# A mixture of experts unrolled into the attention's program, its tiles taken 7 to 0, and x loaded two tiles earlier

## The chip, the cores and the metric

One core of a Trainium2 chip runs the kernel. The metric is the device time of one execution in microseconds (us). The runs shown of the kernel before took 2547.36, 2548.16 and 2548.80 us, median 2548.16.

TensorE (PE) multiplies and writes PSUM, which has eight banks of 512 f32 columns; VectorE (DVE), ScalarE (ACT) and GpSimd (POOL) compute; SyncE (SP) issues all of this kernel's DMAs. Each engine runs its own instructions in order and waits on semaphores; an instruction that waits holds back everything behind it on its engine.

## The reference, cut to what matters

Four residual blocks on x of 4096 rows by 256, each behind a layer norm:

```
x = x + attention(ln(x))          # 16 heads of 16, causal, softmax
x = x + experts(ln(x))            # 8 experts 256x256, the 2 best gates, softmax over them
x = x + landmark_attention(ln(x)) # 64 landmarks (rows idx of ln(x)), inverse of their kernel
x = x + ln(x) @ sign(weight).T
```

The experts are all computed, and the gates that were not picked are zero. For the gate, the logits' ranks decide. The third block needs the transposed ln(x) of all rows and the 64 landmark rows, so it can begin only when the second is done with all.

## The kernel before, in words

All work goes by tiles of T = 512 rows (NT = 8), each of SUB = 4 parts of 128 rows. build (line 1700) calls setup, attend, mix and nystrom one after the other.

**attend** (line 457) is one block. Each engine walks the same list `order` and picks its own items. The list is `project_order()` (line 311), then `attend_order()` (line 363).

- The projection. For tile i: "load" (x to one of two slots x_a, SP, line 561), "stats" and "apply" (layer norm, DVE, lines 99 and 116, with POOL's power between), "turn" (two transposes by PE, L654, copied by ACT), four "q" items (queries and keys, PE L633, in banks 0 and 1), two "v" items (L643), "rest" (each product split in three bf16 parts by ACT, DVE L794, ACT, POOL L843), and "store" (SP writes the parts to DRAM and loads tile i's queries, keys and values back in the layout that the attention needs: six, six and one DMAs). From the third tile on, three maxima units stand behind each step. The list has ("load", i + 2) as the first item of tile i, so behind ("store", i - 1, 1).
- The attention. Four groups of four heads. The tiles of the groups are gone through as 0..7, 7..0, 0..7, 7..0 (ORDER, 32 tiles n = 0 to 31; the last eight are tiles 7 to 0 of the last group). "m" and "d" are the matmuls for the row maxima (L667, and L678 with L680 on the diagonal), which DVE reduces (L807, L810); they rotate over the four banks 4 to 7. "t" turns a tile's maxima into rows (L687), which DVE copies and SP sends to the queries. "s" are scores (L704) in three banks 0 to 2, whose exponential ACT takes (L764); "a" are the weighted sums with four heads side by side (L719) in bank 3, with ACT's copy to ob (L769) at a tile's end and SP's store of it (L543). A planner with costs for each engine wrote this order. The maxima run ahead of the scores, and the last of them ends while tile n = 28 begins; 149 scores are left then. POOL cuts the diagonal probabilities (L849).
- kb0, vb0 hold the keys and values of the groups 0 and 2; kb1, vb1 those of 1 and 3.

**mix** (line 868) has a block for loading: eight DMAs fetch the weight sums of all tiles to inv_den (128 rows), SP loads the weights (w_out, eight w_e, e_bias), DVE takes one reciprocal (L909) and SP writes it to DRAM. Then come ten steps, each a block of its own that ends in a barrier of all engines (L1109): step(-1), step(0), a hardware loop of step(i) for i = 1 to 6, step(7), step(8). A step does up to three things at once:

- start tile i + 1: SP loads den_c, o_c (two DMAs each, L932, L933) and x_c (L934); POOL multiplies o_c by den_c (L1085, two); PE projects (L942, "out"), DVE adds x and takes the statistics, POOL and ACT normalize (L131), PE transposes (L139, "turn") and ACT copies; logits (L949); DVE ranks and picks; rows (L956); biases (L962); DVE adds.
- the experts of tile i: 16 units, each of two experts for one part of 128 rows (L979, four matmul instructions), in three banks; DVE adds both with their gates (L1036, L1040).
- finish tile i - 1: statistics (L1046, L1049), normalizing, transposes (L139), copy to xn3t (L1098), and the landmark rows by a product with a one-hot matrix (L968).

The parts of "start" stand behind fixed units: "out" behind unit 4, "add" 5, "turn" 8, logits 9, ranks 10, pick 11, rows 13, biases 14. "Finish" is behind units 0, 1 and 5. At the beginning of each step, copies bring xt, x and the gates over from their "next" tiles (L1093, L1076, L1026).

**nystrom**, behind all, is not touched.

Of the kernel before, what the change touches and what calls it, by code (L numbers as in the profile page):

```python
# [27 lines left out]
P = 128  # L28
N = 4096
# [38 lines left out]
LOOP_SEMS = 72  # L68
# [243 lines left out]
def project_order():  # L312
# [10 lines left out]
    order = [("load", 0), ("load", 1), ("stats", 0), ("apply", 0), ("turn", 0, 0), ("turn", 0, 1), ("stats", 1), ("apply", 1)]  # L323
# [14 lines left out]
    for i in range(NT):  # L338
        if i + 2 < NT:
            order.append(("load", i + 2))  # L340
# [115 lines left out]

def attend(nc, io, k, ps, scr):
# [3 lines left out]
             "scores", "probs", "cut", "summed", "max_ps", "max_used", "neg_max", "turned", "out_sb", "dve", "ones", "ones_b", "mask"]  # L461
    order = project_order() + attend_order()
# [11 lines left out]
    with ExitStack() as ctx:  # L474
# [6 lines left out]
        kb = [sb("kb0", [P, G, N], BF16)]  # L481
        vb = [sb("vb0", [P, N // P, G * 2 * DH])]
        qb = sb("qb", [P, QSLOTS, G, T], BF16)
# [7 lines left out]

        with ExitStack() as early:
            eb = lambda n, shape, dt=F32: early.enter_context(nc.sbuf_tensor(n, shape, dt))
            x, xn, xt = eb("x_a", [P, 2, SUB, D]), eb("xn_a", [P, SUB, D]), eb("xt_a", [P, 2, DC, T])
            rest = eb("rest", [P, 4, T])
            w = eb("w_qkv", [P, 3, DC, D])
            qkp = eb("part", [P, 2, 2, 3, DC, T], BF16)
            v = eb("v_a", [P, 2, SUB, H, 2 * DH])
        pb = sb("pb", [P, PSLOTS, G, T])
        kb.append(sb("kb1", [P, G, N], BF16))  # L500
        vb.append(sb("vb1", [P, N // P, G * 2 * DH]))
        ob = sb("ob", [P, OSLOTS, T])
# [5 lines left out]
        with nc.Block() as block:  # L508
            @block.sync
            def _(sp):  # L510
# [56 lines left out]
                for st in order:  # L567
                    n = st[1]
                    if st[0] == "load":
# [37 lines left out]
            def _(pe):  # L607
# [13 lines left out]
                for st in order:  # L621
                    n = st[1]
                    if st[0] == "q":
# [100 lines left out]
            def _(act):  # L724
                for st in order:
                    n = st[1]
                    if st[0] == "q":
# [44 lines left out]
            def _(dve):  # L772
# [3 lines left out]
                ch.link(dve.memset(mx[:, :, :, 0, 1], MASKED))  # L776
                for u in order:
                    n = u[1]
                    if u[0] == "stats":
# [50 lines left out]
            def _(pool):  # L830
# [4 lines left out]
                pool.wait_ge(wsem["ones"], 1)  # L835
                for st in order:
                    if st[0] == "stats":
# [7 lines left out]
                for i, q in enumerate(CUT):  # L845
                    n, c = CHUNKS[q]
                    pool.wait_ge(sem["probs"], G * (q + 1))
                    part = pb[:, q % PSLOTS, :, query_offset(n, c):query_offset(n, c) + P]
                    pool.affine_select(out=part, in_=part, pattern=[[0, G], [1, P]], compare_op=ALU.is_ge, fill=0.0,  # L849
                                       base=0, channel_multiplier=-1).then_inc(sem["cut"], 1)  # L850
                    pool.wait_ge(sem["cut"], i + 1)
        nc.all_engine_barrier(sems_to_clear=cleared(sem))

# [3 lines left out]

FINISH_NORM, FINISH_HOT, FINISH_TURN, START_OUT, START_ADD, START_TURN, START_GATE, START_PICK, START_ROWS, START_BIAS = 0, 1, 5, 4, 5, 8, 10, 11, 13, 14


def mix(nc, io, k, ps, scr):
    XP, TP, EP, LP = 0, 2, 4, 7
    EBANKS = 3
    UNITS = SUB * E // 2
# [832 lines left out]
def build(nc, io, out, stages=("attend", "mix", "nystrom")):  # L1700
# [6 lines left out]
    with ExitStack() as ctx:  # L1707
# [26 lines left out]
        if "attend" in stages:  # L1734
            attend(nc, io, k, ps, scr)
# [33 lines left out]
```

## Time and profile before

| | |
|---|---|
| median of the runs | 2548.16 us |
| the profiled execution | 2544.62 us |
| its span, first to last instruction | 2542.9 us |
| PE busy | 2349.5 us (92%) |
| DVE busy | 1898.4 us (75%) |
| ACT busy | 1442.8 us (57%) |
| POOL busy | 281.9 us (11%) |
| granted clock of TensorE, mean | 0.957 |
| projection | to 222 us |
| attention's end | 1728.3 us |
| first and last expert matmul | 1791.65 and 2149.8 us |

A row of the timeline has the start in us, the duration, engine, line, operation, output and inputs, shapes and how many instructions it merges; in brackets stands how long the engine was idle before, and what ended that. The clock 1.00 is 2.4 GHz, 0.50 is 1.2 GHz; a value between is a mean over both. A busy PE may still be one that works at the lower level.

### The profile page before, as it was taken

The page shows a single profiled execution, that of the slowest core. Times are in us where ns is not written, and L with a number is a line of the kernel's source. Part 1 is how long each engine was busy: PE and PEld are TensorE (multiplying, and loading weights), DVE is VectorE, ACT ScalarE, POOL GpSimd, SP SyncE. Part 2 cuts the span into 40 slices and gives each one's busy share as a digit, 9 for nine tenths or more (in the row PEclk, how much of TensorE's full clock was granted, in tenths as well). Part 3 has the DMA queues.
Part 4 walks back from the last instruction along what each step waited for, and adds up shares of the span by engine and source line. Part 5 has one row for each costly group of instructions (what it writes and reads, how often), then busy time and mean ns, then how long its engine had stood idle before and what let it go on. Part 6 is the DMA issues. An engine that isn't in the chain of part 4 may idle for free. (4 is left out here: it accounts for less than half of the span.)

```text
span 2542.9 us, 37820 instructions
## 1 busy us (share of the span) xinstructions
PE 2349.5 (92%) x13660; PEld 1025.6 (40%) x13660; DVE 1898.4 (75%) x4142; ACT 1442.8 (57%) x2852; POOL 281.9 (11%) x406
## 2 busy tenths in 40 slices
PE   5779999999999999999999999983899888899898
PEld 3442333333333433333333333322444444566455
DVE  4678898888888889998888988601455555788675
ACT  2333777777777776777777777771111111576553
POOL 3221000000000001000000000001011110000453
PEclk8887999999999999999999999996899999999999
DMA  4562210001101103110000000002110100000001
GB/s 143 175 191 77 58 40 27 10 11 32 32 7 33 37 22 94 33 32 11 2 10 12 6 5 5 6 9 79 35 40 25 49 25 1 1 2 1 1 26 42
DMA packets 93678, 91.89 MB, mean 36 GB/s; under 512 B 10416, under 2 KB 80960, under 8 KB 93504
## 3 DMA queue, kind: packets, MB, share of 16 engines
q1 hardware_dynamic: 93504, 89.62, 11.6%
q8 instruction: 103, 1.69, 0.3%
q14 instruction: 71, 0.58, 0.1%
HBM read 55.37 MB, written 33.82 MB: 35 GB/s over the span
## 5 line engine op out<-in xcount | busy, mean ns | idle before, releaser
L807 DVE TENSOR_REDUCE mx<-ps 128x1 f32<-128x512 f32 (+3 forms) x2176 | 1234.4, 635 | 148.5 <-PE ps L667 145.9
L764 ACT ACTIVATE pb<-ps 128x512 f32<-128x512 f32 (+3 forms) x2304 | 1086.7, 587 | 433.5 <-PE ps L704 431.3
L704 PE MATMUL ps<-qb,kb 98*128 98x512 bf16 (+3 forms) x2304 | 797.8, 364 | 12.1 <-ACT pb L764 5.0
L667 PE MATMUL ps<-kb,qb 96*128 96x512 bf16 (+3 forms) x2176 | 753.0, 367 | 28.6 <-DVE mx L807 27.9
L719 PE MATMUL ps<-pb,vb 128*32 128x512 f32 (+2 forms) x4608 | 515.7, 565 | 0.8 <-POOL pb L849 0.8
L704 PEld LDWEIGHTS ps<-qb,kb 98*128 98x128 bf16 x2304 | 218.5, 97 | 391.0 <-ACT pb L764 226.7
L667 PEld LDWEIGHTS ps<-kb,qb 96*128 96x128 bf16 x2176 | 207.5, 98 | 353.3 <-DVE mx L807 202.3
L979 PE MATMUL ps<-w_e,xt_c 128*128 128x512 f32 x512 | 242.8, 623 | 21.9 <-ACT xt_c L1093 21.9
L849 POOL TENSOR_SCALAR_AFFINE_SELECT pb<-pb 128x512 f32<-128x512 f32 x128 | 81.2, 634 | 1452.9 <-ACT pb L764 1452.9
L719 PEld LDWEIGHTS ps<-pb,vb 128*32 128x32 f32 x4608 | 120.5, 109 | 236.2 <-issue 138.1
L979 PEld LDWEIGHTS ps<-w_e,xt_c 128*128 128x128 f32 x512 | 98.1, 199 | 139.5 <-issue 108.4
L1036 DVE SCALAR_TENSOR_TENSOR x_c<-ps,gate,x_c 128x256 f32<-128x256 f32 x120 | 57.7, 481 | 114.2 <-PE ps L979 113.7
L1452 DVE SCALAR_TENSOR_TENSOR w_inv<-col_inv,sc_inv,w_inv 128x64 f32<-128x64 f32 x512 | 106.1, 280 | 2.3
L810 DVE TENSOR_REDUCE mx<-ps 128x4 f32<-128x512 f32 x128 | 88.1, 688 | 11.5 <-PE ps L680 10.0
L633 PE MATMUL ps<-xt_a,w_qkv 128*128 128x512 f32 x128 | 70.1, 678 | 9.9 <-DVE rest L794 9.1
L909 DVE RECIPROCAL inv_den<-inv_den 128x512 f32<-128x512 f32 x1 | 3.4, 3353 | 98.8 <-DMA inv_den<-attn_sums 98.8
L131 ACT ACTIVATE xn_c<-x_next,off_c,rstd_c 128x256 f32<-128x256 f32 x32 | 16.6, 589 | 92.6 <-POOL off_c L124 92.6
L1254 PE MATMUL ps<-la,area 97*128 97x256 f32 x256 | 65.9, 403 | 1.3 <-ACT area L1581 1.3
L942 PE MATMUL ps<-w_out,o_c 128*128 128x256 f32 x128 | 37.3, 456 | 27.7 <-POOL o_c L1085 27.7
L131 ACT ACTIVATE fn_c<-x,foff_c,frstd_c 128x256 f32 (+1 forms) x32 | 16.6, 589 | 74.4 <-POOL foff_c L124 74.4
L1466 DVE RECIPROCAL area<-area 128x512 f32<-128x512 f32 x16 | 53.7, 3353 | 0.6
L1254 PEld LDWEIGHTS ps<-la,area 97*128 97x128 f32 x256 | 48.4, 199 | 7.2 <-ACT area L1581 1.5
(257 smaller groups left out, 1857.8 us busy)
## 6 DMA issues: line engine op xcount, KB each, us to landing
qb<-q_parts SPq DMA_DIRECT2D x192, 64.0 KB, 2.6
kb<-k_parts SPq DMA_DIRECT2D x192, 64.0 KB, 2.8
v_ones<-v_a SPq DMA_DIRECT2D x8, 1024.0 KB, 5.6
vb<-v_ones SPq DMA_DIRECT2D x32, 256.0 KB, 3.4
attn_sums<-ob SPq DMA_DIRECT2D x32, 256.0 KB, 2.2
q_parts<-part SPq DMA_DIRECT2D x24, 256.0 KB, 4.5
k_parts<-part SPq DMA_DIRECT2D x24, 256.0 KB, 2.7
x_a<-in_L_attn_x SPq DMA_DIRECT2D x8, 512.0 KB, 4.5
```

Source lines behind the costliest of these rows:

```text
L633: mm = pe.matmul(ps[:, o % 2, :], w[:, a, ic, c * P:(c + 1) * P], xt[:, i % 2, ic, :], start=(ic == 0), stop=(ic == DC - 1))
L667: pe.matmul(ps[:, bank, 0:wide], qb[0:KROWS, n % QSLOTS, j, s * P:(s + 1) * P], kb[g % 2][0:KROWS, j, b * T:b * T + wide], start=True, sto ...
L704: pe.matmul(ps[:, u % SSLOTS, o:T], kb[g % 2][0:SROWS, j, c * P:(c + 1) * P], qb[0:SROWS, n % QSLOTS, j, o:T], start=True, stop=True).then ...
L719: mm = pe.matmul(ps[32 * j:32 * j + 32, AV, o:T], vb[g % 2][:, c, 32 * j:32 * j + 32], pb[:, q % PSLOTS, j, o:T], start=(c == 0), stop=(q ...
L764: act.activation(pb[:, q % PSLOTS, j, o:T], ps[:, u % SSLOTS, o:T], ACT.Exp).then_inc(sem["probs"], 1)
L807: dve.tensor_reduce(mx[:, n % 2, j, s, at:at + 1], ps[:, bank, 0:wide], AX, ALU.max).then_inc(sem["max_used"], 1)
L810: dve.tensor_reduce(mx[:, n % 2, :, s, 0], ps[:, bank, :].rearrange("p (j n) -> p j n", j=G), AX, ALU.max).then_inc(sem["max_used"], 1)
L849: pool.affine_select(out=part, in_=part, pattern=[[0, G], [1, P]], compare_op=ALU.is_ge, fill=0.0, base=0, channel_multiplier=-1).then_inc ...
L979: mm = pe.matmul(ps[:, EP + n % EBANKS, :], xt[:, c, s * P:(s + 1) * P], we[:, c, e:e + 2, :].rearrange("p e n -> p (e n)"), start=(c == 0 ...
L1036: ch.link(dve.scalar_tensor_tensor(out=x1[:, s, :], in0=bank[:, 0:D], scalar=gate[:, s, e:e + 1], in1=(x1n if n == 0 else x1)[:, s, :], op ...
L1254: mm = pe.matmul(ps[:, slot(("D", i, s)) + g // 2, (g % 2) * D:(g % 2 + 1) * D], ak[i % 2][0:LROWS, g, s * P:(s + 1) * P], laf[0:LROWS, g] ...
L1452: ins = dve.scalar_tensor_tensor(out=w[:, j, :], in0=col[:], scalar=sc[:, j:j + 1], in1=w[:, j, :], op0=ALU.mult, op1=ALU.add)
```

## The change

- The mixture's steps become items ("mix", kind, p) of the attention's order, so that there is one block and no loop: p is the place in MIX_ORDER, which is the tiles 7 to 0. The work of a tile is the same, but its x1, xt and gates have two slots each, so the copies at a step's start go.
- The reciprocal of the weight sums is taken tile by tile: "den" loads 16 rows by 512 columns, DVE takes the reciprocal. "in" writes it to DRAM, waits for that, and loads den_c, o_c and x_c; POOL multiplies.
- Places in the order: the weights behind the last sums of n = 23, "den" of p = 0 behind those of n = 25, "in" of p = 0 behind n = 27, "den" of p = 1 behind n = 29. The rest of "start" for p = 0 stands between the scores behind the last maximum: "out" behind the third of them, "add" the 9th, "turn" the 29th, logits the 37th, ranks the 41st, pick the 45th, rows the 57th, biases the 65th. It uses banks 4 to 7.
- Behind the attention follow for p = 0 to 8: "in" of p + 1, the units of p with "start" of p + 1 and "finish" of p - 1 at the places of before, and "den" of p + 2 behind unit 1.
- In the projection, x of tile i + 4 is asked for behind "apply" of tile i + 2, ahead of ("store", i, 1); those of tiles 2 and 3 in front.
- POOL's cuts of the diagonal take their place in the order of the scores. The buffers in SBUF are laid out anew: the mixture's lie where kb0, vb0 and the queries lie, x2 and xn3t where pb and kb1 lie.

```diff
-LOOP_SEMS = 72
+LOOP_SEMS = 106
-    order = [("load", 0), ("load", 1), ("stats", 0), ("apply", 0), ("turn", 0, 0), ("turn", 0, 1), ("stats", 1), ("apply", 1)]
+    order = [("load", 0), ("load", 1), ("stats", 0), ("apply", 0), ("load", 2), ("turn", 0, 0), ("turn", 0, 1), ("stats", 1), ("apply", 1), ("load", 3)]
     for i in range(NT):
-        if i + 2 < NT:
-            order.append(("load", i + 2))
         step(("q", i, 0))
...
             order.append(("apply", i + 2))
+            if i + 4 < NT:
+                order.append(("load", i + 4))
         step(("v", i, 1), ("rest", i, 3), ("store", i, 1))
...
+def mix_order():
+    order = []
+    for p in range(NT + 1):
+        more = p + 1 < NT
+        if more:
+            order.append(("mix", "in", p + 1))
+        for n in range(UNITS):
+            if p < NT:
+                order.append(("mix", "e", p, n))
+            if p and n == FINISH_NORM:
+                order.append(("mix", "fnorm", p - 1))
+            if p and n == FINISH_HOT:
+                order.append(("mix", "hot", p - 1))
+            if p and n == FINISH_TURN:
+                order.append(("mix", "fturn", p - 1))
+            if p + 2 < NT and n == FINISH_HOT:
+                order.append(("mix", "den", p + 2))
+            for at, kind in ((START_OUT, "out"), (START_ADD, "add"), (START_TURN, "turn"), (START_TURN + 1, "logits"), (START_GATE, "ranks"),
+                             (START_PICK, "pick"), (START_ROWS, "rows"), (START_ROWS + 1, "bias")):
+                if more and n == at:
+                    order.append(("mix", kind, p + 1))
+    return order
...
+def with_mix(order):
+    last = {n: order.index(("a", n, SUB * (t + 1) - 1)) for n, t in enumerate(ORDER)}
+    first = len(ORDER) - NT
+    ends = max(i for i, st in enumerate(order) if st[0] in ("m", "t", DIAGONAL))
+    put = {last[first - 1]: [("mix", "weights")], last[first + 1]: [("mix", "den", 0)], last[first + 3]: [("mix", "in", 0)],
+           last[first + 5]: [("mix", "den", 1)]}
+    scores = [i for i, st in enumerate(order) if st[0] == "s" and i > ends]
+    for item, at in zip(start_items(0), (2, 8, 28, 36, 40, 44, 56, 64)):
+        put.setdefault(scores[at], []).append(item)
+    return [x for i, st in enumerate(order) for x in [st] + put.get(i, [])] + mix_order()
...
+        elif kind == "den":
+            i = MIX_ORDER[p]
+            for n in (i, 2 * NT - 1 - i, 2 * NT + i, 4 * NT - 1 - i):
+                sp.wait_ge(stored[n % OSLOTS], 16 * (n // OSLOTS + 1))
+            if p:
+                sp.wait_ge(sem["r_out"], 16 * p)
+            sp.dma_start(self.inv[:], scr.o.rearrange("(h r) n -> r h n", h=H)[DH][:, i * T:(i + 1) * T]).then_inc(sem["d_in"], 16)
+        elif kind == "in":
+            i = MIX_ORDER[p]
+            sp.wait_ge(sem["inv"], p + 1)
+            sp.dma_start(scr.r[i], self.inv[:]).then_inc(sem["r_out"], 16)
+            sp.wait_ge(sem["r_out"], 16 * (p + 1))
+            if p:
+                sp.wait_ge(sem["o_ps"], SUB * p)
+                sp.wait_ge(sem["m_var"], SUB * p)
...
+            for c in range(DC):
+                sp.dma_start(self.den[:, c], bc(rv[i, c], 1, [H // DC, DH, T])).then_inc(sem["den_in"], 16)
+                sp.dma_start(self.o[:, c], ov[i, 0, c]).then_inc(sem["o_in"], 16)
+            sp.dma_start(self.x[:], io["L0_attn_x"].rearrange("o (i s p) d -> (o i) p s d", s=SUB, p=P)[i]).then_inc(sem["xc_in"], 16)
...
+        if kind == "out":
+            if p == 0:
+                pe.wait_ge(self.wsem["in_"], 16 * (E + 2))
+            else:
+                pe.wait_ge(sem["biased"], SUB * p)
+            if p == 1:
+                pe.wait_ge(sem["out_sb"], len(ORDER))
+            pe.wait_ge(sem["on"], DC * (p + 1))
...
+        if kind == "den":
+            if p == 0:
+                dve.memset(self.hot[:], 0.0).then_inc(self.wsem["zero"], 1)
+            dve.wait_ge(sem["d_in"], 16 * (p + 1))
+            dve.reciprocal(self.inv[:], self.inv[:]).then_inc(sem["inv"], 1)
...
+    order = with_mix(project_order() + attend_order())
...
-        step(-1, start=True, experts=False, finish=False)
-        step(0, start=True, experts=True, finish=False)
-        with nc.Fori(1, NT - 1) as i:
-            step(i, start=True, experts=True, finish=True)
-        step(NT - 1, start=False, experts=True, finish=True)
-        step(NT, start=False, experts=False, finish=True)
```

## Rows read from the trace of the kernel before

In a row of windows stand the stretch, its length, then the busy us (and instructions) of PE, PE's weight loads, DVE, ACT and POOL, the granted clock, the DMA share and GB/s.

**Rows 1.** Windows by stage: attention, its tail, the bridge, the mixture.
```profile
222.00:1516.00 1294.00, 1291.67 (x8320) 478.98 (x8321) 1153.39 (x2053) 943.20 (x1993) 65.36 (x103) 1.00 0.09 26
1640.00:1728.30 88.30, 76.92 (x450) 20.66 (x449) 0.00 (x0) 65.28 (x151) 10.15 (x16) 0.96 0.03 10
1728.30:1791.60 63.30, 18.04 (x54) 12.63 (x54) 11.89 (x31) 4.93 (x10) 4.60 (x7) 0.56 0.24 75
1791.60:2149.80 358.20, 324.55 (x988) 167.53 (x988) 194.98 (x528) 59.35 (x116) 47.43 (x78) 0.95 0.10 31
```

**Rows 2.** Waits of DVE, 30 to 222 us: total, times, longest.
```profile
DVE st_a L99 <- DMA x_a<-in_L_attn_x: 39.9, 5, 13.0
```

**Rows 3.** Timeline of DVE in the projection.
```profile
60.38 1.41 DVE L99 BATCH_NORM_STATS2 st_a<-x_a 128x6 f32<-128x256 f32 x4 [12.99 <-DMA x_a<-in_L_attn_x]
...
67.29 0.69 DVE L810 TENSOR_REDUCE mx<-ps 128x4 f32<-128x512 f32 x1 [0.74 <-PE ps L680]
...
161.97 0.68 DVE L794 SCALAR_TENSOR_TENSOR rest<-ps,part 128x512 f32<-128x512 f32 x1
...
175.87 0.68 DVE L794 SCALAR_TENSOR_TENSOR rest<-ps,part 128x512 f32<-128x512 f32 x1
```

**Rows 4.** Timeline of SP's issues; last row: KB each, median us to landing.
```profile
52.13 2.77 SPq L533 DMA_DIRECT2D kb<-k_parts  x6
...
55.49 0.44 SPq L561 DMA_DIRECT2D x_a<-in_L_attn_x  x1
...
kb<-k_parts SPq DMA_DIRECT2D x192, 64.0 KB, 2.8
```

**Rows 5.** Timelines around n = 25's end, one landing, the reciprocal, a narrow cast.
```profile
1518.11 0.63 ACT L769 ACTIVATE ob<-ps 128x512 f32<-128x512 f32 x1
...
1519.06 0.38 PE L667 MATMUL ps<-kb,qb 96*128 96x512 bf16 x1
...
inv_den<-attn_sums SPq DMA_DIRECT2D x8, 32.0 KB, 1.8
...
1738.45 3.35 DVE L909 RECIPROCAL inv_den<-inv_den 128x512 f32<-128x512 f32 x1 [98.83 <-DMA inv_den<-attn_sums]
...
1638.94 0.68 DVE L825 CAST cr<-ps 8x512 bf16<-8x512 f32 x1 [0.72 <-PE ps L687]
```

**Rows 6.** Attention's tail: timeline, a landing, one period's window.
```profile
1633.69 0.60 ACT L769 ACTIVATE ob<-ps 128x512 f32<-128x512 f32 x1
...
1638.79 0.82 PE L704 MATMUL ps<-qb,kb 98*128 98x512 bf16 x3
...
attn_sums<-ob SPq DMA_DIRECT2D x32, 256.0 KB, 2.2
...
1649.15:1654.36 5.21, 4.55 (x25) 1.10 (x24) 0.00 (x0) 4.02 (x8) 0.00 (x0) 1.00 0.01 3
```

**Rows 7.** Timeline: "out" of step(-1); a tile's inputs from issue to product.
```profile
1761.23 6.38 PE L942 MATMUL ps<-w_out,o_c 128*128 128x256 f32 x16 [17.99 <-POOL o_c L1085]
...
1791.16 0.62 SPq L932 DMA_DIRECT2D den_c<-weight_sums_inverse  x1
...
1800.10 2.49 POOL L1085 TENSOR_TENSOR o_c<-o_c,den_c 128x512 f32<-128x512 f32 x2 [8.09 <-DMA o_c<-attn_sums]
```

**Rows 8.** Timeline of PE in the loop of the mixture, tiles 1 and 2.
```profile
1856.19 1.88 PE L979 MATMUL ps<-w_e,xt_c 128*128 128x512 f32 x4
1857.91 1.04 PE L139 MATMUL ps<-ident,fn_c 128*128 128x128 f32 x8
...
1860.75 5.42 PE L979 MATMUL ps<-w_e,xt_c 128*128 128x512 f32 x12
...
1882.07 1.98 PE L979 MATMUL ps<-w_e,xt_c 128*128 128x512 f32 x4
1886.85 11.87 PE L979 MATMUL ps<-w_e,xt_c 128*128 128x512 f32 x20 [2.79 <-ACT xt_c L1093]
1898.55 3.62 PE L942 MATMUL ps<-w_out,o_c 128*128 128x256 f32 x16
```

More of the change, by code:

```diff
@@ L454, in attend_order @@
     return order
+FINISH_NORM, FINISH_HOT, FINISH_TURN, START_OUT, START_ADD, START_TURN, START_GATE, START_PICK, START_ROWS, START_BIAS = 0, 1, 5, 4, 5, 8, 10, 11, 13, 14
+MIX_ORDER = [ORDER[n] for n in range(len(ORDER) - NT, len(ORDER))]
+UNITS = SUB * E // 2
+EBANKS = 3
+EP, LP = 4, 7
+MIX_NAMES = ["d_in", "inv", "r_out", "den_in", "o_in", "xc_in", "m_dve", "m_pool", "on", "o_ps", "m_var", "m_rstd", "off", "m_xn",
+             "tn_ps", "tn", "gl_ps", "expo", "expd", "gate", "gt_ps", "gt", "bias_ps", "biased", "e_ps", "e_used", "f_var", "f_rstd",
+             "f_off", "f_xn", "f_ps", "f_out", "hot", "l_ps"]
@@ new lines, in start_items @@
+def start_items(p):
+    return [("mix", x, p) for x in ("out", "add", "turn", "logits", "ranks", "pick", "rows", "bias")]
+def mix_order():
[20 more added lines that the diff above has]
+    return order
@@ L490, in attend @@
         onesb = sb("onesb", [SROWS - KROWS, T], BF16)
[L492 to L502, printed above, removed]
+        lx = sb("lx", [M, D])
+        high_ctx, low_ctx = ctx.enter_context(ExitStack()), ctx.enter_context(ExitStack())
+        high = [high_ctx.enter_context(nc.sbuf_tensor(n, shape, F32)) for n, shape in
+                (("x1_d", [P, SUB, D]), ("xt_d", [P, DC, T]), ("fn_c", [P, SUB, D]))]
+        high_ctx.close()
+        qb = sb("qb", [P, QSLOTS, G, T], BF16)
+        mixer = Mix(io, k, ps, scr, sem, msem, lambda n, shape: low_ctx.enter_context(nc.sbuf_tensor(n, shape, F32)), high)
+        low_ctx.close()
+        kb = [sb("kb0", [P, G, N], BF16), k.kb1]
+        vb = [sb("vb0", [P, N // P, G * 2 * DH]), vb1]
         def uses(n, slots):
@@ L568, in _ @@
                     n = st[1]
-                    if st[0] == "load":
+                    if st[0] == "mix":
+                        mixer.sync(sp, st, stored)
+                    elif st[0] == "load":
                         load_x(n)
@@ L622, in _ @@
                     n = st[1]
+                    if st[0] == "mix":
+                        mixer.tensor(pe, st)
+                        continue
                     if st[0] == "q":
@@ L844, in _ @@
                         pool.wait_ge(sem["p3"], 4 * i + o + 1)
[L845 to L851, printed above, removed]
@@ L1697, with build @@
     pass
-def build(nc, io, out, stages=("attend", "mix", "nystrom")):
+def build(nc, io, out, stages=("attend", "nystrom")):
     scr = Names()
```

468 lines of the change are left out of this document (227 added, 241 removed).

## The prediction

> **What bounds the kernel now.** I first read the table of windows, one line for each stage [rows 1]. For 1294 us of attention PE is busy all the time at a granted clock of 1.00, so nothing is to be won there unless the order on PE changes. The last 88.3 us of the attention hold no maxima: DVE does nothing, and ACT's exponentials and PE take turns. Then come 63.3 us in which PE works 18.0 at a clock of 0.56, and the mixture, 358.2 us with PE busy 324.6. Next the list of waits of DVE: in the projection it stood still for 39.9 us in five waits for a tile of x [rows 2]. Last the timelines of SP, POOL and PE around each edge. Three things are touched: the projection, the attention's tail with the bridge behind it, and the mixture's loop. The landmark stage behind them keeps its 393 us.
>
> **Projection.** SP issued x of tile 3 at 55.49, behind the stores and 13 loads of tile 0 (the last group of six began at 52.13), and DVE's statistics waited for it [rows 3, 4]. The change asks for x two tiles earlier, ahead of those. It costs SP nothing new, eight loads stay eight; the new wait, SP for "apply" of tile i+2 before ("store", i, 1), holds back little, because that store waits for products made after it. All 39.9 us go. What is late next: (a) tile 0's keys. The first reduction of a maximum stood at 67.29 [rows 3]; less the 13.0 of the first wait, 54.3, but the keys are issued from 52.13 for 2.77 and land 2.8 later, at 57.7 [rows 4]: 3.4 us lost. (b) PE and DVE themselves. From the last "rest" of tile 5 to that of tile 6, where no x is waited for, 13.9 us passed (175.87 less 161.97) [rows 3], without statistics and apply (3.2 us of DVE). I take 39.9 less 3.4, **36.5 us off**. Bounds: 9.6 (only the first wait less the keys) and 41 (all of it, and a faster clock).
>
> **The reciprocal for tile 7 (index 0), among the maxima.** It stands on DVE behind the last sums of tile n = 25. Their copy to ob began at 1518.11 and took 0.63; SP then issues the store (0.3) and the row load (0.6), which lands 1.8 later, at 1521.5 [rows 5]. The reciprocal of 512 columns took 3.35 on 128 partitions [rows 5]; the new one has 16. No row shows 16, but a cast of 8 partitions by 512 took 0.68 [rows 5], no less for few partitions than the 0.69 or so of full ones, so I take 3.35, with 0 as the other end. DVE is free at 1524.8 and the first bank 0.5 later, 1525.3. PE has four banks for maxima; the fourth behind this place was filled at 1519.06 and the next wanted at 1519.5 [rows 5]. PE stands still for 5.8 us, and ACT with it, as scores are queued behind that maximum. **6 us on** (2.5 to 9). The weights' ten issues on SP, the same queue as the rows of maxima, take some 5 us (0.5 each), about 200 steps of the order ahead of the next row that waits there: nothing. The reciprocal for tile 6 falls where DVE is idle: nothing.
>
> **The first tile's chain in the tail.** SP starts "in" behind the store of n = 27: copy to ob at 1633.69 plus 0.6, store 0.33, so 1634.6. Then the write of the inverse (0.6, as the issue of the next load) [rows 7], its landing, 2.2 as for attn_sums [rows 6], then the five loads and POOL's two products. That last piece took 11.4 us in the loop (SP at 1791.16; POOL at 1800.10 plus 2.49) [rows 7]. The product is ready at 1648.8. But "out" stands behind the third score after the last maximum, which PE reached at 1639.5 (three scores from 1638.79, 0.22 each) [rows 6]. PE **waits 9.2 us**, with all scores behind it. The 16 matmuls of "out" took 3.62 when PE came from work and 6.38 when it came from idleness at the lower clock [rows 7, 8]; after 9.2 us idle I take 6.4. ACT has some 1 us left to do meanwhile, so its exponentials lose 14.6. The rest of the chain is ACT's normalizing, copies and exponential (2.1, 1.0, 0.2, 0.6 in the timeline) and PE's transposes, logits, rows and biases (1, 1.7, 0.4, 1.9): 8.9 us. In 5.21 us of this tail ACT works 4.02 and PE 4.55 [rows 6], so of 8.9 a part hides; all additive is one end, none the other, and I take 6. DVE and POOL are idle. Sum: **20.6 us on** (8 to 26).
>
> **Bridge and mixture.** From the end of the attention, 1728.3, to the last expert matmul, 2149.8, lie 421.5 us [rows 1]. The new stretch, by PE alone:
> - a full tile in the loop. From 1856.19 to 1884.05 (11 of 16 units, finish, turn, logits, rows, biases) 27.9 us passed; 5 units of 1.72 (1857.91 less 1856.19) and "out", 3.6 less 0.1 of overlap, make 39.9 [rows 8]. Six such tiles: 239.4. The 2.8 us without work at each step's barrier, and the slow units after it, go [rows 8]. The copies at the start go with them, and lay on no other path.
> - tile index 0: no finish (2.84, from 1857.91 to 1860.75 [rows 8]), so 37.1. But its "out" needs the inputs of index 1, whose loads stand on SP behind the last store: 1729.3, plus 0.6, 2.2 and 11.4, 1743.5. PE is there after 5 units, at 1736.9: 6.6 us of wait, and 2.8 for "out" at the lower clock. 46.5.
> - the last tile: 16 units and a finish, 30.4.
> Together 316.3, against 421.5: **105.2 us off**. DVE gets six reciprocals of 3.35 behind unit 1. PE has 3 banks and then "out": DVE has done units 0 and 1, the statistics of the tile before, hot, the reciprocal and unit 2 about 10.6 us into the tile by my count, and unit 5 wants unit 2's bank at 12: hidden by "out"; without it 1 or 2 us a tile would show. Inputs of later tiles are asked for a tile ahead. Range of this term: 90 to 112.
>
> The first rows of a burst after idleness [rows 7] tell what the waits cost. The page "TensorE: Matmul & The Clock Gate" of the Trainium skill, section "Why this matters for your kernels", warns that a gap between bursts sends the gate back to half rate, and this speaks against a change that puts three new waits on PE; the trace agrees ("out" 6.38 against 3.62). By that rule the wait at the reciprocal would be followed by slow matmuls too, some 2 us more than my sum.
>
> **Sum.** -36.5 + 6 + 20.6 - 105.2 = -115.1 us. The profiled execution of before took 2544.6 (span 2542.9 and 1.7 around it); it would take 2429.5. The median of the shown runs, 2548.2, lies 3.5 above it, so I say **2433**.
>
> **Rivals.**
> - A: the projection keeps its pace, since the queue of SP (12 us of issues a tile) or PE now ends each tile's wait. Only 9.6 us come: 2460. For it: behind every tile the thirteen loads are issued in one run of 8 us [rows 4], and the keys of tile 0 are late already in my own sum. Against: 13.9 us for a tile without the wait [rows 3].
> - B: the mixture's tiles stay as long as they were, because DVE's reciprocal or POOL's order gives the barrier's idle time back as a wait of PE, for six tiles (before, 358.2 less the last tile's 30.4 are 46.8 us for each of seven, against 39.9): 41 us more, 2474. For: DVE and POOL get work at the start of each tile. Against: DVE works 195 of 358 us [rows 1].
> - C: the first tile's inputs come in time for "out", because the loads land sooner with idle queues. Of the 14.6 us only the 3.6 of "out" itself stay: 2422. For: the tail's DMA share is 0.03. Against: 9.2 us is more than half of the loads' whole way, and the loop's share was low too, 0.10 [rows 1].
> - D, slower: PE, now without pauses in matmuls of f32, is held at the lower level of its clock through the mixture. Its 316 us would nearly double, 2740; it decides from 115 of 300, when some 38% of the mixture's work runs at 1.2 GHz. For: the loop's clock is 0.95 on the mean. Against: 1.00 over 1294 us of unbroken work [rows 1].
> The change does what it says in the order of instructions; that the loads move but x comes late all the same is part of A.
>
> **Chances.** Forecast 0.63, A 0.14, B 0.10, C 0.11, D 0.02. 0.2% is about what a measurement of this kernel can tell from no change. All but D are faster by far more; I keep 0.01 for no change and 0.02 for slower. The range: with all four terms at their good ends the forecast gives 2406; with reciprocal, tail and mixture at their bad ends (3, 5.4 and 15 us more) it gives 2456. C lies inside, and A is taken in: 2405 to 2462, B and D left out.
>
> **What would show it.** After: no DVE wait for x over 1 us behind tile 2, and the attention's steady part begun near 186 instead of 222; a PE wait for DVE of 5 to 6 us at the first reciprocal; a PE wait for o_c of 9 us in the tail and one of 6 to 7 behind the fifth expert unit; the first expert matmul within 1 us of the last sums; tiles of 40 us at a clock near 1.00. The forecast is wrong if the projection shrinks by less than 25 us, if the tiles stay over 43, or if the tail grows by less than 10.

## The result: 0.96 of the time before, and 16 us more than predicted

The changed kernel takes 2448.8 us (median of four executions, 2442.0 to 2449.5), the kernel before in the same comparison 2548.5 (2547.4 to 2553.8). The ratio is 0.960, 95% interval 0.9577 to 0.962. The profiled execution took 2449.5 with a span of 2447.8, against 2542.9 before: 95.1 us less. 2433 (2405 to 2462) had been predicted.

### The profile after

The table of windows, cut at the same events as [rows 1] (columns as there): the attention's steady part, its tail, index 0 of the mixture, and the rest of it.

```profile
187.00:1480.00 1293.00, 1285.90 (x8233) 479.11 (x8317) 1151.50 (x2049) 942.91 (x1991) 65.64 (x103) 1.00 0.10 28
1614.00:1723.30 109.30, 87.94 (x504) 29.35 (x504) 11.55 (x29) 68.53 (x157) 14.43 (x22) 0.91 0.06 19
1723.30:1775.20 51.90, 41.54 (x121) 21.94 (x117) 24.87 (x59) 4.51 (x8) 6.78 (x8) 0.87 0.24 69
1775.20:2051.40 276.20, 268.23 (x873) 141.35 (x871) 189.08 (x460) 45.18 (x77) 35.07 (x62) 0.99 0.11 30
```

The steady part is as long as it was. The 63.3 us of bridge at a clock of 0.56 are gone. The granted clock of the tail is lower than it was (0.91, was 0.96), and that of index 0 is 0.87.

**Projection.** The waits of DVE from 30 to 187 us, then its timeline, then ACT's first copy of sums.

```profile
DVE rest L1095 <- ACT part L1030: 10.0, 6, 2.5
DVE mx L1108 <- PE ps L962: 8.9, 11, 1.4
DVE mx L1111 <- PE ps L975: 5.2, 2, 4.7
```
```profile
58.01 0.69 DVE L1111 TENSOR_REDUCE mx<-ps 128x4 f32<-128x512 f32 x1 [4.70 <-PE ps L975]
```
```profile
201.64 0.60 ACT L1066 ACTIVATE ob<-ps 128x512 f32<-128x512 f32 x1 [0.33 <-PE ps L1014]
```

No wait for x is left of the 39.9 us of [rows 2]. The one larger wait is the one that was named as next, for tile 0's keys: the reduction that stood at 67.29 [rows 3] stands at 58.01. The first copy of sums to ob, at 236.87 before, comes 35.2 us earlier, and that of n = 25 (1518.11 in [rows 5], 1482.74 now) 35.4.

**First reciprocal.** Timeline of DVE, then of PE, where the reciprocal for index 0 stands among the maxima.

```profile
1486.11 3.34 DVE L648 RECIPROCAL inv_den<-inv_den 16x512 f32<-16x512 f32 x1 [2.86 <-DMA inv_den<-attn_sums]
```
```profile
1483.90 0.38 PE L999 MATMUL ps<-qb,kb 98*128 98x512 bf16 x1
1489.78 0.61 PE L962 MATMUL ps<-kb,qb 96*128 96x512 bf16 x1 [5.50 <-DVE mx L1108]
1490.18 0.63 PE L999 MATMUL ps<-qb,kb 98*128 98x512 bf16 x1
...
1495.02 2.65 PE L1014 MATMUL ps<-pb,vb 128*32 128x512 f32 x16
1497.60 0.39 PE L962 MATMUL ps<-kb,qb 96*128 96x512 bf16 x1
```

And the windows before, in and after the slow stretch (the clock is the third number from the end):

```profile
1478.00:1484.00 6.00, 5.93 (x54) 2.46 (x47) 5.09 (x10) 3.92 (x11) 1.27 (x2) 1.00 0.01 3
1489.80:1495.00 5.20, 5.20 (x12) 1.63 (x12) 4.88 (x9) 2.98 (x5) 0.00 (x0) 0.50 0.00 0
1498.00:1504.00 6.00, 6.00 (x36) 2.19 (x35) 5.40 (x9) 4.33 (x9) 0.00 (x0) 1.00 0.00 0
```

The reciprocal takes 3.34 on 16 partitions, as 3.35 on 128 [rows 5]. PE waits 5.50 for DVE, and its matmuls then take 0.63 for 0.38 until 1497.6. From the copy of n = 25 to that of n = 26 it is 71.85 us, was 62.96: 8.9 more.

**Tail.** Timelines of ACT, SP, POOL and PE around the chain of index 0.

```profile
1607.22 0.60 ACT L1066 ACTIVATE ob<-ps 128x512 f32<-128x512 f32 x1
...
1608.21 0.70 SPq L563 DMA_DIRECT2D weight_sums_inverse<-inv_den  x1
1610.24 0.68 SPq L574 DMA_DIRECT2D den_c<-weight_sums_inverse  x1
...
1620.12 2.60 POOL L714 TENSOR_TENSOR o_c<-o_c,den_c 128x512 f32<-128x512 f32 x2 [14.54 <-DMA o_c<-attn_sums]
...
1622.87 5.36 PE L591 MATMUL ps<-w_out,o_c 128*128 128x256 f32 x16 [9.72 <-POOL o_c L714]
```

Each step of the prediction is there, in its order: the write and the loads 12 us ahead of the product, PE waiting 9.72 us for it, and "out" at the lower clock (5.36, against 3.62 in [rows 8]). From the copy of n = 27 to the first expert matmul 116.1 us pass; the same stretch of before, to the attention's end, was 94.6 [rows 1, 6].

**Mixture.** Timeline of PE from the first expert matmul; the rows of "out" that follow are one tile apart. Then the waits of PE in the mixture.

```profile
1723.34 8.85 PE L626 MATMUL ps<-w_e,xt_c 128*128 128x512 f32 x20
1740.15 6.43 PE L591 MATMUL ps<-w_out,o_c 128*128 128x256 f32 x16 [7.96 <-POOL o_c L714]
...
1755.53 2.16 PE L139 MATMUL ps<-ident,xn_c 128*128 128x128 f32 x8 [2.08 <-ACT xn_c L131]
1757.48 2.82 PE L626 MATMUL ps<-w_e,xt_c 128*128 128x512 f32 x4
...
1783.80 3.62 PE L591 MATMUL ps<-w_out,o_c 128*128 128x256 f32 x16
...
1824.78 3.62 PE L591 MATMUL ps<-w_out,o_c 128*128 128x256 f32 x16
...
1865.62 3.62 PE L591 MATMUL ps<-w_out,o_c 128*128 128x256 f32 x16
...
1906.02 3.62 PE L591 MATMUL ps<-w_out,o_c 128*128 128x256 f32 x16
...
1949.34 3.62 PE L591 MATMUL ps<-w_out,o_c 128*128 128x256 f32 x16
```
```profile
PE ps L610 <- DVE gate L676: 8.2, 7, 2.3
PE ps L591 <- POOL o_c L714: 8.0, 1, 8.0
...
```

Index 0 (1723.34 to 1775.22) takes 51.9 us. The tiles behind it take 41.0, 40.8, 40.4, 43.3, and two more of 40.5 and 39.6: 245.7 for six. The last takes 30.5. Together 328.1, against 421.5 from 1728.3 to 2149.8 before. That PE waits for DVE's gate seven times, 8.2 us in all (2.6 in seven before), was not in the prediction.

### The profile page after: what moved, and what is told of

It reads as the page before. It is cut to its first block and busy times, and to the rows that moved or that the text cites. A ratio compares the mean times of both kernels' runs of the same rounds, so it can differ in the third digit from the quotient of the medians.

```text
span 2447.8 us, 37243 instructions
## 1 busy us (share of the span) xinstructions
PE 2319.8 (95%) x13558; PEld 1016.7 (42%) x13660; DVE 1918.9 (78%) x4133; ACT 1433.0 (59%) x2820; POOL 276.8 (11%) x398
## 5 line engine op out<-in xcount | busy, mean ns | idle before, releaser
L962 PE MATMUL ps<-kb,qb 96*128 96x512 bf16 (+3 forms) x2176 | 753.5, 367 | 12.7 <-DVE mx L1108 10.4
L626 PE MATMUL ps<-w_e,xt_c 128*128 128x512 f32 x256 | 118.0, 608 | 0.0
L626 PE MATMUL ps<-w_e,xt_d 128*128 128x512 f32 x256 | 114.6, 596 | 0.0
L691 DVE SCALAR_TENSOR_TENSOR x_c<-ps,gate,x_c 128x256 f32<-128x256 f32 x64 | 30.4, 475 | 67.3 <-PE ps L626 67.0
L131 ACT ACTIVATE fn_c<-x,foff_c,frstd_c 128x256 f32<-128x256 f32 x32 | 16.6, 588 | 107.8 <-POOL foff_c L124 107.8
L626 PEld LDWEIGHTS ps<-w_e,xt_c 128*128 128x128 f32 x256 | 48.0, 194 | 53.8 <-issue 50.7
L626 PEld LDWEIGHTS ps<-w_e,xt_d 128*128 128x128 f32 x256 | 47.4, 190 | 54.9 <-issue 50.6
L928 PE MATMUL ps<-xt_a,w_qkv 128*128 128x512 f32 x128 | 63.1, 619 | 0.8 <-ACT xt_a L1050 0.8
L691 DVE SCALAR_TENSOR_TENSOR x_d<-ps,gate,x_d 128x256 f32<-128x256 f32 x64 | 30.4, 475 | 41.1 <-PE ps L626 40.8
L975 PE MATMUL ps<-kb,qb 96*128 96x128 bf16 x512 | 50.2, 220 | 9.3 <-issue 3.2
L648 DVE RECIPROCAL inv_den<-inv_den 16x512 f32<-16x512 f32 x8 | 26.7, 3336 | 39.2 <-DMA inv_den<-attn_sums 39.2
```

Of the source, the lines that this page charges most:

```text
L626: mm = pe.matmul(ps[:, EP + u % EBANKS, :], self.xt[p % 2][:, c, s * P:(s + 1) * P], self.we[:, c, e:e + 2, :].rearrange("p e n -> p (e n) ...
L691: ch.link(dve.scalar_tensor_tensor(out=x1, in0=bank[:, 0:D], scalar=g[:, e:e + 1], in1=x1, op0=ALU.mult, op1=ALU.add))
L928: mm = pe.matmul(ps[:, o % 2, :], w[:, a, ic, c * P:(c + 1) * P], xt[:, i % 2, ic, :], start=(ic == 0), stop=(ic == DC - 1))
L962: pe.matmul(ps[:, bank, 0:wide], qb[0:KROWS, n % QSLOTS, j, s * P:(s + 1) * P], kb[g % 2][0:KROWS, j, b * T:b * T + wide], start=True, sto ...
```

## The experiments

Times are medians, each with its ratio to the kernel before measured on the same chip; in brackets stand the ratio and its 95% interval. For short, b1 is the kernel with the loads alone, e1 the one without them, e2 has "out" later, e3 the first reciprocal behind the maxima, e4 POOL's product behind DVE's gate, and e5 the inputs of index 1 early. That of the changed kernel is 0.9599 (0.9577 to 0.962). A span and all readings of a trace are of one execution. Of the changed kernel that was the longest of the four, of b1, e2, e3, e4, e7, e9 and e10 the shortest, so differences from its span are mostly some us larger than the ratios give, and both are given. The line numbers of some of these kernels are up to 5 higher than those of the changed one.

### The x loads, alone and undone

b1_loads_only is the kernel before with the three edits of the loads; e1_old_loads is the changed kernel without them:

```diff
-order = [..., ("apply", 0), ("load", 2), ("turn", 0, 0), ("turn", 0, 1), ("stats", 1), ("apply", 1), ("load", 3)]
+order = [..., ("apply", 0), ("turn", 0, 0), ("turn", 0, 1), ("stats", 1), ("apply", 1)]
     for i in range(NT):
+        if i + 2 < NT:
+            order.append(("load", i + 2))
...
             order.append(("apply", i + 2))
-            if i + 4 < NT:
-                order.append(("load", i + 4))
```

> The kernel before with only the loads of x moved two tiles up; the mixture keeps its loop and its bridge. My theory: the five waits of DVE for x (39.9 us) go and 4.7 us of wait for tile 0's keys come, as in the changed kernel, whose first copy to ob stood 35.2 us earlier. So the first ob copy at 201 to 202 instead of 236.9, all behind it shifted by the same, and a time of 2513 (2510 to 2516). Rival: part of the 35 us comes from the new layout of the buffers or from POOL's cuts being in the order, not from the loads; then this kernel gains less, 15 to 30 us.

> The changed kernel with the x loads of the projection put back to their old places. My theory: the loads are worth 35 to 37 us and nothing of that depends on the rest of the change, so the span rises from 2447.8 to about 2484 and the first ob copy comes at 237 again. Rival: part of the gain was taken up later, in the tail, so that the span rises by under 30.

Measured: the loads alone 2512.5 us (0.9856, 0.9838 to 0.9874), without them 2481.0 (0.9741, 0.9722 to 0.976). The first copy to ob, in the timeline of ACT of the one and of the other:

```profile
203.49 0.60 ACT L769 ACTIVATE ob<-ps 128x512 f32<-128x512 f32 x1 [0.33 <-PE ps L719]
```
```profile
236.82 0.60 ACT L1066 ACTIVATE ob<-ps 128x512 f32<-128x512 f32 x1 [0.33 <-PE ps L1014]
```

33.4 and 35.2 us at the first sums; in spans 35.9 off the kernel before, and 31.4 on the changed one (2479.2 against 2447.8); by the ratios 36.7 and 36.2. The 31.4 lies between my theory (35 to 37) and its rival (under 30); the chain of ob copies shows no taking up later in the attention, where e1 lies 35 us behind at n = 25, 26 and 31 alike. Of the missing 4 us 3.0 lie in index 0, where PE waited 6.67 us for the product and "out" took 5.38 in this execution (7.96 and 6.43 in the changed kernel's). So the loads are worth about 35 and don't depend on the rest, and b1's rival (15 to 30) is out. How early the first sums come is itself not fixed: in the nine kernels here with the early loads on top of the changed order, the changed one included, they stand between 200.2 and 204.6.

### "out" of index 0 later

```diff
-    for item, at in zip(start_items(0), (2, 8, 28, 36, 40, 44, 56, 64)):
+    for item, at in zip(start_items(0), (20, 26, 46, 54, 58, 62, 74, 82)):
```

> The changed kernel with the first tile's chain 18 scores later in the tail (out behind the 21st score instead of the 3rd, the others with it). My theory: the tail grew by some 21 us because PE stood 9.7 us before out and then ran it at the lower clock (5.4 us). Eighteen scores take 11.7 us at 5.21 for 8, more than the 9.7, so the wait is gone and out takes 3.6: 9.7 + 1.8, less 1 us that ACT had left to do, 10 to 11 us off, 2438. Rival: the wait is not what costs, as ACT's exponentials are the bound and the chain's own work (PE 9, ACT 4) is what is paid: then under 3 us.

Measured: 2433.7 us (0.9548, 0.953 to 0.9565), span 2429.2. The timeline of PE at "out":

```profile
1626.19 1.37 PE L999 MATMUL ps<-qb,kb 98*128 98x512 bf16 x3 [0.26 <-ACT pb L1061]
1627.39 3.62 PE L591 MATMUL ps<-w_out,o_c 128*128 128x256 f32 x16
```

The wait is gone and "out" takes 3.62. The tail falls from 116.1 to 104.75 us, 11.4 for 9.72 of wait and 1.74 of slow "out". The span fell by 18.6. The other 7.2 lie where this edit changes nothing by intent: the first sums came 3.0 later, index 0 was 2.3 shorter, the tiles behind it 3.8 and the landmark stage 4.0 (below). By the ratios the gain is 13 us. The theory was right in its cause, and in the tail in its size (10 to 11 expected); the price of the wait is the wait plus the slow work behind it, as far as the parts add up.

### The first reciprocal behind the last maxima

```diff
-    put = {..., last[first + 1]: [("mix", "den", 0)], last[first + 3]: [("mix", "in", 0)],
+    put = {..., ends: [("mix", "den", 0), ("mix", "in", 0)],
...
-    for item, at in zip(start_items(0), (2, 8, 28, 36, 40, 44, 56, 64)):
+    for item, at in zip(start_items(0), (36, 42, 62, 70, 74, 78, 90, 98)):
```

> The changed kernel with the first reciprocal and the loads behind it moved from among the maxima to behind the last maximum, and the chain 34 scores later so that it still finds its inputs. My theory: both the 8.9 us at the first reciprocal (DVE's wait for the row 2.9, the reciprocal 3.3, the slow matmuls behind it) and the 10 to 11 us of the wait for the first out go: 19 to 20 us off, 2429. Rival: the 8.9 us come from something else in that stretch, such as SP's queue or ACT; then 10 to 11 us only, as with the later chain alone.

Measured: 2432.6 us (0.9544, 0.9525 to 0.9562), span 2425.7. From n = 25 to n = 26 it is 62.96 us again: the reciprocal's place among the maxima cost all of the 8.9. In time nothing of it is left: the ratio is that of e2_out_later (0.9548), which keeps the reciprocal in its place, and by time alone the rival would stand. The reason is that the tail, 110.7, is 6 us longer than that of e2_out_later, though PE waits for no product in either. The timelines of POOL, ACT and PE show a collision:

```profile
1636.80 0.64 POOL L1147 TENSOR_SCALAR_AFFINE_SELECT pb<-pb 128x512 f32<-128x512 f32 x1 [7.70 <-ACT pb L1061]
1637.52 0.23 POOL L108 TENSOR_SCALAR rstd_c<-mv_c 128x4 f32<-128x4 f32 x1
1637.83 1.04 POOL L109 TENSOR_TENSOR rstd_c<-rstd_c,neghalf 128x4 f32<-128x4 f32 x1
...
1639.51 2.07 ACT L131 ACTIVATE xn_c<-x_c,off_c,rstd_c 128x256 f32<-128x256 f32 x4 [2.08 <-POOL off_c L124]
...
1642.02 1.53 PE L999 MATMUL ps<-qb,kb 98*128 98x256 bf16 x5 [4.25 <-ACT pb L1061]
...
1643.48 2.95 PE L1014 MATMUL ps<-pb,vb 128*32 128x512 f32 x16
```

The statistics were ready at 1635.6, but POOL's queue holds the cut of a diagonal ahead of them. The cut waits for ACT's exponential of the last score; POOL then needs 2 us for the deviations, and ACT's next instruction is the normalizing that waits for them. ACT stands still for 2.08, PE for 4.25, and the sums behind take 2.95 for the 1.92 that sixteen such matmuls take in its unbroken stretches. This is a reading so far; the last experiments try it.

### POOL's product behind DVE's gate

```diff
         if kind == "in":
+            if p >= 2:
+                pool.wait_ge(sem["gate"], p)
             pool.wait_ge(sem["den_in"], 32 * (p + 1))
```

> The changed kernel with one more wait on POOL: its product o_c by den_c for index 2 and later starts only when the gates of the index before are done. My theory: in the changed kernel the product (2.6 us) runs just when DVE ranks the gates, and two of DVE's operations on 128x256 take 0.7 and 1.5 us instead of 0.42, so the gates come late and PE waits 1.1 to 2.3 us for them in five tiles. With the wait these operations are back at 0.42, PE's wait for the gates back at 0.3 to 0.4 as before the change, and 5 to 6 us go: 2443. Rival: the six new reciprocals make DVE late; they stay, so PE's wait stays above 1 us and the time does not change.

Measured: 2440.9 us (0.9572, 0.9558 to 0.9587), span 2435.2. DVE's ranks, in the timelines of the changed kernel (with POOL's product) and of this one:

```profile
1804.05 2.67 POOL L714 TENSOR_TENSOR o_c<-o_c,den_c 128x512 f32<-128x512 f32 x2 [8.46 <-DMA o_c<-attn_sums]
...
1804.89 0.71 DVE L662 TENSOR_TENSOR more<-lg 128x256 f32<-128x256 f32 x1
1805.53 1.48 DVE L663 TENSOR_TENSOR ties<-lg 128x256 f32<-128x256 f32 x1
...
1807.15 0.42 DVE L666 TENSOR_TENSOR ties<-ties,before 128x256 f32<-128x256 f32 x1
```
```profile
1802.32 0.42 DVE L662 TENSOR_TENSOR more<-lg 128x256 f32<-128x256 f32 x1
1802.65 0.42 DVE L663 TENSOR_TENSOR ties<-lg 128x256 f32<-128x256 f32 x1
...
1806.30 2.62 POOL L716 TENSOR_TENSOR o_c<-o_c,den_c 128x512 f32<-128x512 f32 x2 [13.28 <-DVE gate L676]
```

With the product out of their way both operations of DVE take 0.42, PE's waits for the gate fall from 8.2 us to 1.9 in seven, and each full tile takes 39.61: the 39.9 of the prediction. Six tiles are 237.6 us, 8.0 less. In e1, e2, e3 and e5, where the product stands as in the changed kernel, the six took 245.2, 241.8, 242.0 and 244.0, so the collision costs 4 to 8 us. By the ratios the gain is 7 us, and the intervals of the two kernels overlap; it is the trace that shows it. DVE's six reciprocals are still in their places, so they were not the cause. In the changed kernel DVE's second operation starts at 1805.53 and ends at 1807.01, 0.29 after POOL's second product (1806.72), as if it had stood until that was through. The Trainium skill's page "SBUF — State Buffer", section "SBUF: two separate sides", says that VectorE with two SBUF inputs and GpSimd share one pair of ports, which the first takes for its whole instruction while the other stands; the trace agrees in where the long operations end. In the loop of before, the barrier kept the two apart: the product started 8.5 us after the first expert matmul of its step (1800.10 [rows 7]), the ranks 34.3 (1825.95). Now its loads are asked for as soon as their buffers are free, and it starts 28.8 us into the tile, beside the ranks.

### Inputs of index 1 ahead of the attention's end

```diff
+            if p:
+                order.append(("mix", "in", p + 1))
-            order.append(("mix", "in", p + 1))
+            order.append(("mix", "mul", p + 1))
...
-           last[first + 5]: [("mix", "den", 1)]}
+           last[first + 5]: [("mix", "den", 1)], last[first + 6]: [("mix", "in", 1)]}
+    put[last[first + 3]].append(("mix", "mul", 0))
...
-        if kind == "in":
+        if kind == "mul":
             pool.wait_ge(sem["den_in"], 32 * (p + 1))
```

> The changed kernel with SyncE's item of inputs for index 1 (the write of the reciprocals and the five loads) placed behind the last but one ob of the attention, not behind the attention's end; GpSimd's product keeps its place. My theory: in index 0 TensorE waited 7.96 us for the product because these loads are asked for only at the attention's end, and the out behind the wait ran slowly (6.43 us). With the loads early the wait goes and out takes 3.6 to 3.9: index 0 falls from 51.9 to 41 to 42.5 us, and the span falls by 9 to 10, to about 2438. Rival: index 0 is long because no finish of a tile before fills TensorE between out and turn (its waits for ScalarE and VectorE, 2 to 5 us), and the wait for the inputs only covers what would come anyway: then index 0 stays above 45 and the span falls by under 6.

Measured: 2438.9 us (0.9576, 0.9557 to 0.9595), span 2438.7. "out" of index 1 in the timeline of PE:

```profile
1735.41 3.62 PE L594 MATMUL ps<-w_out,o_c 128*128 128x256 f32 x16
```

It waits for nothing. The "out" after it stands at 1776.77; less the 8.6 from a tile's start to its "out" (five units of 1.72), index 0 takes 1768.2 less 1726.7, 41.5 us, as expected: 10.4 less. PE's wait of 2.1 for ScalarE's xn_c stays, so the rival's cause is real, but it is worth 4 us over the 37.1 of a tile without it, and not the 10. Not all of the 10.4 is this edit's: in e1, e2, e3 and e4, which leave these loads alone, index 0 took 48.8, 49.6, 48.5 and 48.1, with waits of 6.0 to 6.7 for the product, so against them the early inputs save 7 to 8. The span fell by 9.1 only (by the ratios 6 us, the intervals overlap): the tail came out 4 us longer (120.1). Three of them lie between the sums of n = 28 and 29 (33.4 us for 30.3), ahead of the place where the edit puts the loads, and there the granted clock was 0.85 for 0.94: of 33.4 us 5.1 went to the lower level, of 30.3 1.7. What lowered it is open.

### The three repairs together, and where the normalizing stands

e7_all joins the last three edits. The others change only the scores behind which index 0's items stand:

```diff
 e7_all:            (36, 42, 62, 70, 74, 78, 90, 98)
 e8_all_add_later:  (36, 54, 66, 72, 76, 80, 90, 98)
 e10_all_add_clear: (36, 58, 70, 76, 80, 84, 90, 98)
 e9_all_clear:      (36, 58, 70, 76, 78, 82, 86, 108)
```

(out, add, turn, logits, ranks, pick, rows, bias.) The cuts of n = 28 stand behind scores 40, 44, 48 and 52.

> The three repairs together: reciprocal and inputs of index 0 behind the last maxima and the chain 34 scores later (alone 16 to 22 off the changed kernel), GpSimd's product behind VectorE's gate (alone 12 off the span), inputs of index 1 ahead of the attention's end (9 to 10 off expected). If the three pay for separate waits the sum is 38 to 44: a span of 2404 to 2410. Rival: product behind the gate and early inputs share the waits of index 0 (4 us of it came with the first, 51.9 to 48.1), so that the sum is 32 to 36: 2412 to 2416. The unfilled part of index 0 (2.1 for the xn on ScalarE) stays in both.

> As the three repairs together, but the normalizing of index 0 (the item add) stands 12 scores later, behind the cut diagonals of its tile, and turn and logits 4 and 2 later. In the kernel with the late reciprocal alone GpSimd took the cut at 1636.80 ahead of the standard deviations, ScalarE waited 2.08 us for off_c, TensorE then 4.25 for ScalarE, and its next matmuls ran at the lower clock: the tail was 110.7 us against 104.75 with the chain 18 scores later alone. My theory: this order costs the 6, so the tail falls to 104 to 106 and the span lies 5 to 6 below that of the kernel with the three repairs. Rival: the tail is longer because of the two waits of VectorE for inv_den (11.4 us) that now stand behind the last maxima: then the tail stays at 110 to 111 and the two kernels are within 2 us.

> The three repairs together, with the chain of index 0 laid clear of GpSimd's cuts: out stays at score 36, the normalizing goes from 42 (right behind the cut of score 40) to 58 (the cuts of that tile stand behind scores 40, 44, 48 and 52, so that 54, tried before, was again right behind one), turn, logits, ranks, pick and rows at 70, 76, 78, 82, 86, and the biases from 98 (among the short diagonal scores of placing 29) to 108. My theory: the 2 us of GpSimd's standard deviations behind a cut, with ScalarE's wait for off_c and TensorE's slow matmuls after it, cost some 4 of the tail, and the biases among short scores 1 to 2: the tail falls from 110.5 to 104 to 107 and the span to 2407 to 2410. Rival: the tail is long because of the reciprocal's and the chain's work as such (TensorE is short of time there): then it stays within 1.5 us of 110.5.

> As the last, but rows and biases stay at 90 and 98: only the normalizing (58), turn (70), logits (76), ranks (80) and pick (84) move. By my theory this takes ScalarE's wait of 2.08 for off_c away and some 3 to 4 us from the tail (106 to 107.5); what is left against the kernel with the biases at 108 is the price of biases among short scores.

| | time, us | ratio, interval | span | tail |
|---|---|---|---|---|
| e7_all | 2416.7 | 0.9494, 0.9477 to 0.9511 | 2413.2 | 110.4 |
| e8_all_add_later | 2417.7 | 0.9500, 0.9481 to 0.952 | 2415.0 | 113.4 |
| e10_all_add_clear | 2413.2 | 0.9477, 0.9458 to 0.9497 | 2407.6 | 105.1 |
| e9_all_clear | 2412.7 | 0.9478, 0.9457 to 0.950 | 2410.4 | 110.0 |

(Tail: from the copy of n = 27 to the first expert matmul.) e7_all gained 34.6 us of span and not 38 to 44 (by the ratios 27). The rival's number came, 2412 to 2416: alone the three took 3.4, 3.8 and 10.4 us from index 0, together 9.9. That the wait is shared is only part of it. e1 and e2 took 3.0 and 2.3 from index 0 without any edit to it, so what e3 and e4 took is mostly the long index 0 of the changed kernel's one execution, counted three times in the expectation.

e8_all_add_later missed my theory, and in its tail the rival too (110 to 111): the tail grew. Its place, 54, is right behind the cut of score 52, and ACT waited 1.87 us for off_c as before. e10_all_add_clear puts the normalizing past them. Its timelines of POOL, ACT and PE:

```profile
1640.07 0.63 POOL L1152 TENSOR_SCALAR_AFFINE_SELECT pb<-pb 128x512 f32<-128x512 f32 x1 [2.67 <-ACT pb L1066]
1640.79 0.23 POOL L108 TENSOR_SCALAR rstd_c<-mv_c 128x4 f32<-128x4 f32 x1
...
1643.39 2.10 ACT L131 ACTIVATE xn_c<-x_c,off_c,rstd_c 128x256 f32<-128x256 f32 x4
...
1646.03 0.39 PE L1004 MATMUL ps<-qb,kb 98*128 98x512 bf16 x1 [2.02 <-ACT pb L1066]
```

POOL is done before ACT arrives; ACT does not wait, PE stands still for 2.02 in place of 4.25, and the tail is 5.2 us shorter than e7_all's. In the spans 5.6 us are seen, in the ratios 0.17%, which their intervals don't separate. So this order behind the cut comes with a tail some 5 us longer. Not all of that is the wait, as the windows of the whole tail in e7_all, e10_all_add_clear and e9_all_clear show (the clock is the third number from the end):

```profile
1598.18:1708.53 110.35, 95.02 (x548) 31.20 (x547) 19.30 (x42) 73.57 (x168) 14.43 (x22) 0.92 0.10 31
1598.90:1704.03 105.13, 92.31 (x548) 30.62 (x546) 19.30 (x42) 73.66 (x168) 14.40 (x22) 0.95 0.10 31
1599.59:1709.58 109.99, 97.68 (x549) 31.59 (x547) 19.16 (x42) 73.86 (x168) 14.41 (x22) 0.91 0.10 30
```

An estimate from these rows: a stretch at a mean clock of c loses (1 - c) of its length to the lower level, if PE has work all the while. That is 8.5 us of e7_all's tail (clock 0.923), 5.1 of e10's (0.951) and 10.2 of e9's (0.907); what remains is 101.8, 100.0 and 99.7, and for e8 (0.895), e3 (0.923) and e2_out_later (0.967) 101.5, 102.2 and 101.3. So of the 5.2 us between e7_all and e10 some 2 are the wait of ACT that went, and over 3 are time at the lower clock. The clock is not chance of an execution: e3 and e7_all, with the same places in the tail, have 0.923 and 110.7 and 110.4 us, and the changed kernel, e1 and e4, again with the same places, 0.912 and 116.1, 115.9 and 116.2. It goes with the order; how, no run here shows.

e9_all_clear does not bear out my second guess, that the biases stand badly among the short scores of n = 29: moved into n = 30, with 4.9 us more of tail and the same time (ratios 0.9478 and 0.9477). By the estimate all of the 4.9 is clock. From n = 28 to 29 little changes (37.8 us, 37.4 in e10), but from 29 to 30 20.9 pass for 17.8, at a granted clock of 0.92 for 1.00. There ACT waits 2.91 us for PE behind the biases, in the timeline of ACT:

```profile
1688.75 4.03 ACT L1066 ACTIVATE pb<-ps 128x512 f32<-128x512 f32 x8 [2.91 <-PE ps L1004]
```

What the place of the biases costs by itself stays open.

## Why the prediction was right, and where it was off

The sum was made against spans: -115.1 predicted, -95.1 measured. The number alone would not have told the forecast from rival A, whose 2460 lies in the range of 2405 to 2462; the traces do. All the larger errors go the same way, so no luck of opposite errors is in it. Step by step (predicted, measured):

| | predicted | measured |
|---|---|---|
| projection | -36.5 | -35.4 |
| reciprocal for index 0 | +6 | +8.9 |
| chain in the tail | +20.6 | +21.5 |
| bridge and mixture | -105.2 | -93.4 |
| from there to the landmark stage | 0 | -0.4 |
| landmark stage | 0 | +3.7 |

- **Projection**: right, by its mechanism and its size, and confirmed alone. Rival A (2460 us) is out. The step "(a) tile 0's keys" held: 4.70 us of new wait for 3.4 reckoned.
- **Reciprocal**: the wait was sized at 5.8 and measured 5.50. What was missing is what followed: matmuls of 0.63 for 0.38 us over 7.8 us, the slow part that I had put outside the sum. The granted clock of TensorE was 0.50, its lower level of 1.2 GHz, behind this wait as behind the long ones. In all, 8.9 less 5.50, 3.4 us were missing. The page "TensorE: Matmul & The Clock Gate" of the Trainium skill, section "Why this matters for your kernels", had warned of gaps like this one, and the prediction had put 2 us on it apart from the sum; the trace agrees, with 3.4 us.
- **Tail**: right by parts: wait 9.72 (9.2), "out" 5.36 (6.4). Rival C is out. e2_out_later shows 11.4 us of it as the price of the wait and the slow "out"; the other 10 are the chain's own work, that of "out" included, for which the prediction had 3.6 and 6.
- **Mixture**: the mechanism was right and the term mis-sized by 11.8 us, the largest error. It has two halves. **Six tiles** took 245.7 for 239.4: the step "DVE gets six reciprocals ... hidden by out" looked for the cost of the new order in the wrong instruction. The reciprocals were hidden; it was POOL's product, which now ran beside DVE's ranks, that delayed the gate. Rival B had named POOL's order and reckoned 41 us for it; it was 8 in this execution, and 4 or more in the others. **Index 0** took 51.9 for 46.5: wait 7.96 (6.6) and slow "out" 6.43 (6.4) as reckoned, but the tile had been counted without its finish, at 37.1, as if nothing but work filled it. With no finish to bridge the time, PE waited 2.08 for ScalarE's xn_c; the transposes behind that took 2.16 (1.04 in [rows 8]) and four matmuls of a unit 2.82 (1.88). That makes 4.1 of the 5.4 missed, the longer wait for the product the other 1.3. In e1, e2, e3 and e4 that wait was 6.0 to 6.7, the 6.6 reckoned, and index 0 took 48.1 to 49.6.
- **Landmark stage**: put at no change, since its instructions are the same; it took 379.3 us before and 383.0 after, at a granted clock of 0.97 and 0.96. I can't put this down to how executions vary: the kernels fall into groups that agree closely. b1_loads_only took 379.3, as the kernel before; e1_old_loads 383.1, as the changed one; e4, e7_all, e8 and e10 381.8 to 382.0, e5 382.7; but e2_out_later and e3_den_after_maxima, which hold the change, 379.0 and 379.2, and e9_all_clear 377.9. So the change does not always cost these 3.7 us, and what decides it stays open.
- **Rival D** (a clock held low through the mixture) is out: 0.99 over 276 us.

## What to carry to other kernels

When a list of instructions is laid out by hand over several in-order queues, read for each moved item what stands directly ahead of it on every queue, above all a short operation on the helper engine that waits for the engine which will wait for its result. Price a wait of TensorE as the wait plus the slow matmuls behind it, and move the consumer back until the transfer has landed: here a wait of 9.72 us cost 11.4, and went by changing eight numbers. Barriers around a loop's body can keep apart instructions of two engines that collide without them, so ask what will run side by side once they are gone. Before an effect of a few us is put down to an edit, compare the same stretch, and its granted clock, in every other trace that leaves that stretch alone.

## What the runs showed of the hardware

- A reciprocal cost by its columns, not its partitions: 3.34 us for 16x512, 3.35 for 128x512.
- A tensor_tensor of DVE on 128x256 f32 in SBUF took 0.42 us alone, and 0.71 and 1.48 beside a POOL tensor_tensor of 128x512 (1.3 each).
- After 5.50 us of idleness PE, busy at full clock for over 1000 us before, ran at 0.61 to 0.63 us a matmul of 512 columns for 7.8 us, then at 0.38 again.
- The same order of instructions had the same granted clock in the attention's tail in three kernels (0.912 in the changed one, e1 and e4) and in two (0.923 in e3 and e7_all); other orders had 0.886 to 0.967.
